# Halo units amid the projections, width columns ahead of q15, first tile's logits ahead of the last value units, last pair's scaling in attention

## The edit

The order of the units, the PSUM slots of the last three, the place of a few steps on every engine and some buffers change; every unit is still computed once.

- The halo units go behind tile 9's units, the halo rows are loaded and normalised ahead of tile 10's, and the halo keys form a group of their own (`HALO`). The width unit goes ahead of (0,15), and the width columns are finished by VectorE within that unit's step.
- The last three units take the slots 1, 2, 1. Scores, logits and exponential of tile 0 are placed among the last units, the scores of tile 1 too.
- The first three value loads are issued ahead of the stores of value tiles 14 and 15.
- Centring and scaling of the last pair (q15 and k15) by GpSimd and its transposes go into attention's first iterations. `wo` is now issued behind the first mask argument and `normalise(15)`.
- The last two casts of w2 go to GpSimd's iterations 13 and 14 of attention, and the first three loads of w1 from iterations 4, 7, 10 to 5, 8, 11.

```diff
-        units += [(p, t) for t in range(4, 14) for p in range(3)]
-        units += [(0, 14), (1, 14), (1, 16), (0, 15), (3, 0), (1, 15), (2, 16), (2, 14), (2, 15)]
+        units += [(p, t) for t in range(4, 10) for p in range(3)] + [(1, 16), (2, 16)]
+        units += [(p, t) for t in range(10, 14) for p in range(3)]
+        units += [(0, 14), (1, 14), (3, 0), (0, 15), (1, 15), (2, 14), (2, 15)]
...
+        bank = [i % 3 for i in range(NU - 3)] + [1, 2, 1]
+
         def slot(i):
-            return (PA[:, 0:1024], PA[:, 1024:2048], PB[:, 0:1024])[i % 3]
+            return (PA[:, 0:1024], PA[:, 1024:2048], PB[:, 0:1024])[bank[i]]
...
                     if p == 2:
-                        vs = vst[t % 3]
+                        j = vk[t]
+                        vs = vst[j % 3]
+                        if t == 14:
+                            v_stored(13)
+                            for k in range(3):
+                                sync.wait_ge(p_n, LAST - 2 + k)
+                                value_load(k)
                         sync.wait_ge(p_silu, evicted[i])
...
-                            sync.wait_ge(p_n, LAST)
-                            for k in range(3):
-                                value_load(k)
...
-                for b in range(17):
-                    if b == 16:
-                        gp.wait_ge(w_np, 1)
-                        mask_arg(gp, 0)
-                        gp.wait_ge(x_n, 17)
-                        mask_arg(gp, 1)
-                        gp.wait_ge(p_ssq, LAST + 2)
-                        gp.memset(pn[0][:], 0.0).then_inc(c_pad, 1)
+                for b in range(15):
                     centre(b)
-                    if b < 16:
-                        normalise(b)
+                    normalise(b)
                     if b >= 1:
-                        gp.dma_start(out=w2b[(b - 1) * 256:b * 256, :], in_=w2[(b - 1) * 256:b * 256, :]
-                                     ).then_inc(s_w2b, 16)
-                    if b == 15:
-                        gp.wait_ge(p_mm, evicted[units.index((0, 15))])
-                        gp.dma_start(out=wo[:]...
+                        w2_cast(b - 1)
+                centre(15)
+                gp.wait_ge(w_np, 1)
+                mask_arg(gp, 0)
+                normalise(15)
+                gp.wait_ge(p_mm, evicted[units.index((0, 15))])
+                gp.dma_start(out=wo[:]...
+                gp.wait_ge(x_n, 17)
+                mask_arg(gp, 1)
+                gp.wait_ge(p_ssq, LAST + 1)
+                pad(0)
                 gp.wait_ge(t_tr, ev_n[lns[LAST - 1]] + 1)
-                gp.memset(pn[1][:], 0.0).then_inc(c_pad, 1)
-                normalise(16)
+                pad(1)
                 for n in range(2, NT + 3):
                     if n == 4:
-                        gp.wait_ge(t_cp, n_ev)
+                        gp.wait_ge(p_n, LAST + 2)
                     if n < NT:
                         mask_arg(gp, n)
-                    if n in (4, 7, 10):
-                        w1_load(gp, (n - 4) // 3)
+                    if n == 2:
+                        centre(16)
+                    if n == 3:
+                        normalise(16)
+                    if n in (13, 14):
+                        w2_cast(n + 1)
+                    if n == 5:
+                        gp.wait_ge(t_cp, n_ev)
+                    if n in (5, 8, 11):
+                        w1_load(gp, (n - 5) // 3)
...
                 for i in range(NU):          # TensorE
-                    if i == NU - 1:
-                        pe.wait_ge(p_silu, evicted[UW + 2])
+                    if i == NU - 2:
+                        pe.wait_ge(p_silu, evicted[max(j for j in range(NU) if bank[j] == 0)])
                         pe.wait_ge(k_halo, 1)
                         score_products(pe, 0)
+                    if i == NU - 1:
+                        pe.wait_ge(c_lg, 1)
+                        score_products(pe, 1)
...
-                pe.wait_ge(c_lg, 1)
-                score_products(pe, 1)
                 pe.wait_ge(c_lg, 2)
                 score_products(pe, 2)
                 turn(0)
-                pe.wait_ge(p_silu, NU - 1)
+                pe.wait_ge(p_silu, evicted[NU - 2])
                 value_products(0)
-                for u in lns[LAST:]:
-                    if u == lns[LAST]:
-                        pe.wait_ge(c_pt, 1)
-                    pe.wait_ge(p_n, ln_of[u] + 1)
-                    transposes(ev_n[u], nbt(ln_of[u]), 128)
                 pe.wait_ge(s_wo, 16)
                 pe.wait_ge(c_o, 1)
+                pe.wait_ge(p_silu, evicted[NU - 1])
                 out_products(pe, 0)
...
                     value_products(n)
+                    if n == 2:
+                        pe.wait_ge(c_pt, 3)
+                        for u in lns[LAST:]:
+                            pe.wait_ge(p_n, ln_of[u] + 1)
+                            transposes(ev_n[u], nbt(ln_of[u]), 128)
```

More of the change, by code:

```diff
@@ L235, in build_nc @@
         units = [(p, t) for p in (0, 2, 1) for t in range(4)]
-        units += [(p, t) for t in range(4, 14) for p in range(3)]
-        units += [(0, 14), (1, 14), (1, 16), (0, 15), (3, 0), (1, 15), (2, 16), (2, 14), (2, 15)]
+        units += [(p, t) for t in range(4, 10) for p in range(3)] + [(1, 16), (2, 16)]
+        units += [(p, t) for t in range(10, 14) for p in range(3)]
+        units += [(0, 14), (1, 14), (3, 0), (0, 15), (1, 15), (2, 14), (2, 15)]
         NU = len(units)
         UW = units.index((3, 0))
-        xo = [t for t in range(15)] + [16, 15]
+        xo = [t for t in range(10)] + [16] + [t for t in range(10, 16)]
         xk = {t: k for k, t in enumerate(xo)}
@@ L243, in build_nc @@
         ln_of = {i: l for l, i in enumerate(lns)}
-        pairs = [lns[2 * b:2 * b + 2] for b in range(15)] + [lns[30:31], lns[31:33]]
+        HALO = 10
+        pairs = [lns[2 * b:2 * b + 2] for b in range(HALO)] + [lns[20:21]] + \
+            [lns[2 * b - 1:2 * b + 1] for b in range(HALO + 1, 17)]
         pair_of = {u: b for b, p in enumerate(pairs) for u in p}
@@ L250, in rows_of, with v_stores @@
             return 128 if t < NT else 16
+        vo = [t for p, t in units if p == 2]
+        vk = {t: j for j, t in enumerate(vo)}
+        def v_stores(slot, upto):
+            return 16 * sum(2 if vo[j] == NT else 1 for j in range(slot, upto, 3))
         def shape_of(b):
-            return (16, 16) if b == 15 else (128, 32)
+            return (16, 16) if b == HALO else (128, 32)
         due = {i: [] for i in range(NU + 5)}
@@ L265, in steps @@
         def steps(lag, moved):
-            at = [(moved.get(k, 3 * k - lag), k) for k in range(4, 17)]
+            first = {k: min(i for i in range(NU) if units[i][0] < 2 and units[i][1] == xo[k]) for k in range(4, 17)}
+            at = [(moved.get(k, first[k] - lag), k) for k in range(4, 17)]
             return {i: [k for j, k in at if j == i] for i in range(NU + 5)}
[L269 to L272, removed]
+        stats_at = steps(10, {4: 1, 5: 6, 6: 8, 7: 9, 11: 23, 12: 26, 13: 28, 14: 31, 15: 34, 16: 37})
+        dev_at = steps(7, {4: 3, 5: 6, 6: 12, 11: 26, 12: 29, 13: 31, 14: 34, 15: 37, 16: 40})
+        norm_at = steps(6, {4: 4, 5: 7, 6: 13, 7: 16, 11: 27, 12: 30, 13: 32, 14: 35, 15: 38, 16: 41})
+        turn_at = steps(2, {4: 11, 6: 17, 16: 44})
         ev_x = {k: k for k in range(4)}
@@ L284, in build_nc @@
                 n_ev += 1
-        svl = at("svl", OT + 20480, [128, E], F32)
+        svl = [at("svl%d" % i, LO + 12288 - 4096 * i, [128, E], F32) for i in range(2)]
         nbl = [at("nbl%d" % i, LO + 2048 * i, [128, E], BF16) for i in range(2)]
@@ L291, in svt, with before @@
         def svt(l):
-            return svl if l == LAST + 1 else sv[l % 4]
+            return svl[l - LAST] if l >= LAST else sv[l % 4]
         def nbt(l):
             return nbl[l - LAST] if l >= LAST else nb[l % 4]
+        bank = [i % 3 for i in range(NU - 3)] + [1, 2, 1]
         def slot(i):
-            return (PA[:, 0:1024], PA[:, 1024:2048], PB[:, 0:1024])[i % 3]
+            return (PA[:, 0:1024], PA[:, 1024:2048], PB[:, 0:1024])[bank[i]]
+        def before(i):
+            return max([j for j in range(i) if bank[j] == bank[i]], default=-1)
         def tslot(e):
@@ L439, in value_load, with v_stored @@
                                        ).then_inc(c_vld[k % 3], 16)
+                def v_stored(t):
+                    for r in range(3):
+                        sync.wait_ge(v_st[r], v_stores(r, vk[t] + 1))
                 for k in range(4):
@@ L455, in _ @@
                     if p == 2:
-                        vs = vst[t % 3]
+                        j = vk[t]
[5 more added lines that the diff above has]
+                                value_load(k)
                         sync.wait_ge(p_silu, evicted[i])
                         if t < NT:
```

(125 more changed lines are left out.)

## What the kernel has to compute

```python
xn = layernorm(x)                                   # x: (4, 4096, 1024)
q  = ln64(silu(xn @ Wq)); k = ln64(silu(xn @ Wk))   # layernorm per head, H=16, D=64
v  = silu(xn @ Wv)
wp = silu(xn @ Wwin + bwin)                         # 2*H columns
width, sharp = sigmoid(wp[..., :H])*8 + .5, sigmoid(wp[..., H:])*9.5 + .5
scores[w] = sum_d(q[l] * k[l + w - 8]) / 8          # window of K = 17 keys
mask = sigmoid((width - |w - 8|) * sharp)
attn = softmax(scores - (1 - mask) * 10000)
att  = silu(sum_w(attn[w] * v[l + w - 8]) @ Wout)
out  = x + att + ffn(xn)                            # 1024 -> 4096 -> 1024, table GELU
```

## Baseline

| | |
|---|---|
| time, median of 3 runs | 833.28 us (831.75 to 834.29) |
| profiled execution | 831.05 us, span 829.5 us (slowest core; the others 817.7 to 826.6) |
| TensorE busy | 757.4 us, 91% |
| VectorE, ScalarE, GpSimd busy | 571.9, 580.5, 421.8 us |
| granted TensorE clock, mean | 0.973 |
| projections, 40 to 220 us | TensorE busy 176.0 of 180 us |
| attention, about 228 to 378 us | five stretches of 12 us between 300 and 360 us: TensorE busy 8.93 to 11.35 us |
| FFN, from 420 us | TensorE busy 404.87 of 409.5 us |

### Profiler output for the unedited kernel

How to read it: one execution, slowest core, us unless ns; L and a number is a source line. 1 busy time by engine, 2 the same in 40 slices (tenths; PEclk the granted TensorE clock), 3 DMA queues, 4 the chain that set the end, 5 groups by cost and what they waited for, 6 DMA issues and landing times.

```text
span 829.5 us, 17420 instructions; the slowest of 8 cores (817.7 to 829.5 us)
## 1 busy us (share of the span) xinstructions
PE 757.4 (91%) x5808; PEld 367.0 (44%) x5808; DVE 571.9 (69%) x789; ACT 580.5 (70%) x804; POOL 421.8 (51%) x281
## 2 busy tenths in 40 slices
PE   0899899999838887998899999999999999999997
PEld 0354455554424554543344444444444444444443
DVE  3457766676647867857779777785876877768742
ACT  2499999999945655557899777677677676676610
POOL 1075867667884766636656454443443344344400
PEclk9999999999976988999999999999999999999999
DMA  8993453443497889669971134252342342532493
GB/s 173 179 224 66 94 125 102 105 102 64 76 176 154 180 225 258 173 201 184 165 153 51 53 114 140 76 179 77 103 153 77 117 137 77 155 100 93 128 305 135
DMA packets 75384, 113.06 MB, mean 136 GB/s; under 512 B 7296, under 2 KB 54400, under 8 KB 75040
## 3 DMA queue, kind: packets, MB, share of 16 engines
q1 hardware_dynamic: 58816, 84.53, 33.4%
q0 software_dynamic: 14032, 25.23, 20.9%
q10 hardware_dynamic: 2448, 2.19, 0.8%
HBM read 116.15 MB, written 29.39 MB: 175 GB/s over the span
## 4 chain that ended last, share of the span: by engine, by line
PE 48%; DMA 4%; issue 1%; DVE 1%; ACT 0%; POOL 0%; SPq 0%; DVEq 0%; ACTq 0%; POOLq 0%
PE PB L1062 12%; PE PA L1062 12%; PE PT L324 12%; PE PA L324 11%; DMA w1t<-w 2%; DMA out<-xe 1%; DMA w2t<-w2b 1%; DMA xe<-res 1%; PE PA L340 0%; DVE ghi L1108 0%; DVE yq L1112 0%; DVE yo L1141 0%; ACT ghi L1189 0%; DVE xe L1123 0%; ACT ix L1171 0%
## 5 line engine op out<-in xcount | busy, mean ns | idle before, releaser
L1210 POOL TENSOR_TENSOR ghi<-ghi,glo 128x512 f32<-128x512 f32 x128 | 187.8, 1467 | 222.6 <-ACT ghi L1189 222.4
L324 PE MATMUL PA<-xnT,w1t 128*128 128x512 bf16 x512 | 122.3, 382 | 3.0 <-DMA w1t<-w 3.0
L324 PE MATMUL PT<-xnT,w1t 128*128 128x512 bf16 x512 | 122.5, 383 | 1.8 <-PEq L423 1.8
L490 POOL TENSOR_TENSOR sv<-sv,bmean 128x1024 f32<-128x1024 f32 (+1 forms) x32 | 62.4, 1966 | 85.6 <-DVE bvar L590 85.6
L1108 DVE SCALAR_TENSOR_TENSOR ghi<-hm,ghi 128x512 f32<-128x512 int32 x128 | 105.7, 826 | 0.4 <-POOL ghi L1210 0.4
L1112 DVE SCALAR_TENSOR_TENSOR yq<-glo,ghi 128x512 int32<-128x512 f32 x128 | 99.8, 779 | 0.2
L1186 ACT ACTIVATE glo<-ix,cg 128x512 f32<-128x512 bf16 x128 | 91.0, 711 | 0.3
L1189 ACT ACTIVATE ghi<-ix,cg 128x512 f32<-128x512 bf16 x128 | 90.9, 710 | 0.0
L324 PEld LDWEIGHTS PA<-xnT,w1t 128*128 128x128 bf16 x512 | 50.1, 98 | 64.0 <-issue 4.8
L324 PEld LDWEIGHTS PT<-xnT,w1t 128*128 128x128 bf16 x512 | 50.3, 98 | 63.0 <-issue 3.5
L1062 PE MATMUL PA<-w2t,hidA 128*128 128x512 bf16 x256 | 75.1, 380 | 3.2 <-ACT hidA L1183 2.8
(11 more groups left out here) (137 smaller groups left out, 1274.1 us busy)
## 6 DMA issues: line engine op xcount, KB each, us to landing
w2t<-w2b SPq DMA_DIRECT2D x110, 256.0 KB, 2.8
xr<-xm SPq DMA_DIRECT2D x16, 512.0 KB, 6.5
w2b<-w POOLq DMA_DIRECT2D x16, 512.0 KB, 5.7
xa<-xm SPq DMA_DIRECT2D x16, 512.0 KB, 6.2
w1t<-w POOLq DMA_DIRECT2D x8, 1024.0 KB, 17.9
res<-att SPq DMA_DIRECT2D x16, 512.0 KB, 5.6
vw<-v_s SPq DMA_DIRECT2D x32, 192.0 KB, 4.8
xe<-res SPq DMA_DIRECT2D x24, 256.0 KB, 3.9
```

Source lines behind the costliest of these rows:

```text
L324: ins = pe.matmul(ps1(g), w1t[:, (i // 4) * 4096 + kc * 512 + (i % 4) * 128:(i // 4) * 4096 + kc * 512 + (i % 4 + 1) * 128], xnT[:, kc * T ...
L490: gp.tensor_tensor(s, s, m.unsqueeze(2).broadcast_to([np_, H, D]), ALU.subtract).then_inc(p_c, 1)
L1210: gp.tensor_tensor(ghi[g % 3][:], ghi[g % 3][:], glo[g % 3][:], ALU.subtract).then_inc(f_dg, 1)
```

## On the chip

The edit cost 1.1% of the run time.

| | before | changed |
|---|---|---|
| time, median of 4 runs | 833.78 us (831.75 to 836.47) | 843.14 us (842.43 to 845.22) |
| ratio, 95% interval | | 1.0111 (1.0075 to 1.0146) |
| span of the profiled execution's slowest core | 829.5 us | 840.9 us |
| TensorE busy | 757.4 us | 760.3 us |
| granted clock, mean of the slowest core | 0.973 | 0.970 |

A forecast was written before the change was run, and what follows sets the result against it. TensorE was taken to bound the kernel nearly everywhere except in the handover from projections to attention. 4 + 2.5 - 1.2 - 1 = 4.3, with the clock 5 us: 828.3 us, 8 times in 10 between 821 and 834.

The forecast's parts named there:

- The handover: Projections to attention, 228 to 252 us: first output products start near 247 instead of 251.29 us, 4 us gained.
- The value products: End of the handover: with value loads issued near 220 us, they start near 238 us, 10 us earlier.
- The output weights: Handover: GpSimd issues them at an estimated 225 us; with 20 us of landing, there at 245 to 247 us.
- The further 2 to 3 us in the second iteration: Attention's second iteration: finds its weights ready, gaining another 2 to 3 us; TensorE idled 3.6 of 12 us there.
- The last pair inside attention: Transposes of the last pair, now inside attention: a cost of 1.2 us.
- The two late casts: Two casts of w2 moved into the end of attention, meeting the loads of w1: about 1 us lost.
- A little back from the clock: Granted clock: a little gained back, taking the sum of 4.3 us to 5 us.
- The other side named, at 836 us: Output weights 5 us later than thought, late casts delaying first FFN loads as much: 836 us; chance of slower 0.15.

## Afterwards

### Why the prediction was wrong

The main cause: moving the last two casts of w2 (256 rows each) from the projections to attention's 13th and 14th iteration costs 5.3 to 5.6 us, and moving the transposes and copies of q15 and k15 into attention's third iteration, with the first three loads of w1 one iteration later behind them, costs 4.0 to 4.1 us. With the casts alone put back the ratio fell from 1.0111 to 1.0047, with the pair and the w1 loads alone put back to 1.0062, with both to 0.9999; the casts alone moved in the kernel before made it 1.0067 (1.0028 to 1.0106). Together that is 9.3 us, the measured loss but for 0.1. That the two together make the loss is clear of the intervals, and so is the cost of the casts. The pair's part was seen twice, as 0.49% (1.0111 less 1.0062) and as 0.48% (1.0047 less 0.9999), but each time between intervals that overlap, so its size is less certain.

Point by point:

- The handover was to give 4 us. That it leaves TensorE idle, behind value loads issued too late, was right. The first output products started 3.9 us earlier, but that number was partly luck. Two other kernels with the pair inside attention, the one with the casts put back and the one with GpSimd's wait moved, started them at 251.8 and 250.8 us instead of 248.7; with the pair put back ahead of them they started at 251.9 to 253.1, and before at 252.6. So the gain lay between 1 and 4 us, and little of it is left where the pair is not moved. The value products were to start near 238 us and started at 244.5, since the weights of tile 0 are ready no sooner than before (VectorE starts on them at 238.9 us, before at 238.8): on the slowest core TensorE stood 7.45 us for VectorE's logits ahead of the turn, where it had stood 9.0 us for the value loads. The output weights were to go out at 225 us and went out at 229.1 (medians of 8 cores).
- The further 2 to 3 us in the second iteration did not come: from turn 1 to turn 2 it takes 6.3 us, before 6.2. That iteration has VectorE's chain of tile 2 to wait for in both kernels: on the slowest core TensorE's scores wait 2.15 us for the weights of tile 1, before 2.25.
- The last pair inside attention was priced at 1.2 us, TensorE's own time for the transposes (measured 1.07). It costs 4.0 to 4.1. The step forgot what the transposes share: their PSUM is that of the next turn, which waited 2.40 us for ScalarE's two copies, while GpSimd waited 9.6 us for the same copies ahead of the next mask. Turns 1 to 6 took 44.7 us with it and 39.6 without; but without it the pair's work lay ahead of turn 1, which came 3.6 us later. Moving GpSimd's wait and the first load of w1 behind other work gained nothing (ratio 1.0138).
- The loads of w1 that go out one iteration later were put at nothing. The step to turn 10 took 13.0, 12.6 and 13.2 us in the three kernels that issue them in iterations 5 (or 6), 8 and 11, and 9.5 to 10.5 us in the four kernels read on all cores that issue them in 4, 7 and 10. No run moved these loads without the pair or its wait, so their share of the 4 us stays open.
- The two late casts were priced at 1 us, and as a delay of w1's loads. They cost 5.3 to 5.6, and in another way. From 325 to 385 us TensorE stands 7.0 to 8.9 us without a cause that the profile names in every kernel with late casts, and 2.4 to 5.1 us in every kernel without (medians of the cores read). The stops come at fixed places of its program: in the changed kernel, after 30 and after 2 of the 64 matmuls of a tile's scores. From one to the next lie 34 + 8 + 16 + 64 + 2 = 124 matmuls, as many weight loads, and 8 semaphore instructions: 256 in all. In the 45 core traces in which every matmul is recorded there are 211 such stops of over 1 us between 262 and 385 us, in the kernel before as well, and in each kernel all of them but two lie whole multiples of 256 instructions apart. The Trainium skill, "Runtime: NRT & Kernel Launch", section "Instruction fetch mechanics", has the engines fetch their program by DMA in blocks of 256 instructions; the spacing agrees, and so does the profile's own DMA queue of kind "instruction": 48 packets of 16384 bytes for TensorE's 12,371 instructions. All but one of the 284 stops of over 1 us between 240 and 385 us, on all cores read, end 1.0 to 1.8 us after such a packet has landed, while only 8 of them land in the 60 us from 325 to 385 (slowest core). That page calls the cost "mostly hidden"; here, beside casts that take a median of 9.1 us to land, one fetch shows as 1.5 to 3.3 us. So these stops are waits for the program itself, as far as a trace can show it, and it is measured that casts in attention bring more of them.
- Each such stop costs twice, as the clock falls behind it. Behind the stop of 3.28 us the granted clock was 0.62 (358.97 to 364.76 us), and the 16 matmuls of the output products took 5.79 us; at the same place without the late casts, where TensorE had not stopped, the clock was 1.00 and they took 3.61. "TensorE: Matmul & The Clock Gate" of the Trainium skill, section "What's actually happening", says that a cold array runs at 1.2 GHz and a busy one at 2.4; the two durations agree with a mix of both.
- "A little back from the clock" was the wrong sign: the mean granted clock fell from 0.979 to 0.970 or 0.971 on the two dies.
- The other side named, at 836 us, had the output weights going out 5 us later than estimated, and late casts. Both happened in part. The output weights went out 4 us later, and on three of the eight cores the first output products waited 3.5 to 3.7 us for them; the casts cost what they did in attention, and not by a delay of the first FFN loads.

Even without its two costs the change shows no gain. With both undone, turn 1 comes 1.1 us ahead of the kernel before and turn 6 0.5 us behind it, both within the scatter of single executions, and the ratio is 0.9999.

Issuing the output weights 7.5 us earlier, on top of both undone, gave a ratio of 0.9939 (0.9896 to 0.9981), although the first output products did not start sooner; where that comes from stays open.

### What to carry to other kernels

Price a moved piece of work by what it shares at its new place (a PSUM slot, an engine's in-order queue, the DMA engines), not by its own busy time: here that was 1.2 against 4 us, and 1 against 5.5. In this kernel the casts were better placed in the projections, with a DMA share of 0.37 from 160 to 200 us, than in attention, with 0.78 from 262 to 372 us (kernel before) and over 300 instructions of TensorE in an iteration of 6.6 us. A gain ahead of a stage counts only if it can still be seen at that stage's end: here attention's second tile was turned 3.1 us earlier and its last 10.1 us later.

### What the runs showed of the hardware

- Busy DMA engines can stop TensorE with no semaphore between them: here for 1 to 7.4 us, at the same place of its program on several cores. Late casts make it happen more often, but it takes neither a cast nor the software queue. In the kernel before, core 1 stood 3.06 us up to 325.41 us with the hardware queue alone at work:

```profile
q1 hardware_dynamic: 1179, 2.28, 91.1%
q8 instruction: 1, 0.02, 0.8%
...
321.72 0.63 PE L388 MATMUL PA<-kT,qT 64*32 64x48 bf16 x59
325.41 0.23 PE L388 MATMUL PA<-kT,qT 64*32 64x48 bf16 x5 [3.06 <-issue]
```

  The first two rows are its DMA queues from 318 to 326 us: packets, MB, share of the 16 engines. Of the 284 stops above, 60 had no packet of the software queue in the 3 us ahead of them or during them.
- The costs of the two parts added up (0.64% and 0.49% apart, 1.12% together), though both act by stops and by the clock.
- A wait that the trace shows as long, 9.6 us on GpSimd, was taken down to 2.1 us by moving it and the load behind it one iteration later, and nothing was gained.
